# A fused chain of six blocks on one core: edges of a graph layer evened out over the partitions, 17 fixed chunks without read-ahead, and value weights made mean-free

## The edit

**Edges.** After the counting has read the keys, columns 192 to 319 of the sorted keys are written to DRAM (`even_dram`) and read back by 32 DMAs. DMA n gives partition p the four columns 4n to 4n + 3 of partition p + n, so each partition receives pieces of 32 partitions. The 128 columns are sorted again, starting from runs of 4: 25 stages of two VectorE instructions, placed three or four a block in the last attending `window_turn`. `take_even` copies the result back and counts. The count that GpSimd reduces is therefore made later, and the reduction stands behind the last `gather_made`. 17 chunks are fixed, without a fetch of an 18th; the loop behind them starts at column 272, and its turns (`late_turn`) have no read-ahead.

**Retention.** `wv` has 128 columns, not 256; VectorE subtracts the mean over each head's 16 columns from it once at the start. `row_mean` and `center` are gone, and the squares are taken straight from GpSimd's `divide`. A mix writes 16 rows a head; the rest of the bank is zeroed once by one matmul.

```diff
+FIXED = 17
+EVEN_AT, EVEN, EVEN_RUN = 192, 128, 4
-        MEAN_AT, VAR_AT, WO_AT = (13, 21, 29, 5), (17, 25, 1, 9), (7, 15)
+        VAR_AT, WO_AT = (17, 25, 1, 9), (7, 15)
@@ sync, behind the loop over load_next and store_last @@
+            region = keys[0][:, EVEN_AT:EVEN_END]
+            sp.wait_ge(cnt_taken, 1)
+            sp.dma_start(even_dram[0:P * EVEN].rearrange("(p n) -> p n", n=EVEN), region).then_inc(even_out, 16)
+            sp.dma_start(even_dram[P * EVEN:].rearrange("(p n) -> p n", n=EVEN), region[0:EVEN // EVEN_RUN, :])\
+                .then_inc(even_out, 16)
+            sp.wait_ge(even_out, 32)
+            for n in range(EVEN // EVEN_RUN):
+                at = n * (EVEN + EVEN_RUN)
+                sp.dma_start(even[:, 0, n * EVEN_RUN:(n + 1) * EVEN_RUN],
+                             even_dram[at:at + P * EVEN].rearrange("(p n) -> p n", n=EVEN)[:, 0:EVEN_RUN])\
+                    .then_inc(edges_in, 16)
@@ tensor @@
-                    last = pe.matmul(banks[:, 6 + V_AT[n] % 2, s * 256:(s + 1) * 256], x_head[:, blk * P:(blk + 1) * P], wv[:],
+                    last = pe.matmul(banks[:, 6 + V_AT[n] % 2, s * P:(s + 1) * P], x_head[:, blk * P:(blk + 1) * P], wv[:],
-                    last = pe.matmul(banks[ROWS * j:ROWS * (j + 1), 4, :],
-                                     v_sb[:, a, head * ROWS:(head + 1) * ROWS], p_slots[r % 2][:, j, :],
+                    last = pe.matmul(banks[ROWS * j:ROWS * j + KD, 4, :],
+                                     v_sb[:, a, head * KD:(head + 1) * KD], p_slots[r % 2][:, j, :],
-            def row_mean(m, p):
-                pe.wait_ge(o_ready, m * PASSES + (p + 1))
-                pe.matmul(banks[:, 7, :], mean_16[:], o_sb[:, p, :], start=True, stop=True).then_inc(hn_mean, 1)
+            for n in range(IMAGES * AHEAD * CHUNK, FIXED * CHUNK, 2):
+                edge_pair(n, 0)
             with pe.Fori(0, TURNS - 1) as outer:
-                with pe.If((outer + 1) * (TURNS * CHUNK) < plain):
+                with pe.If(outer * (TURNS * CHUNK) + FIXED * CHUNK < plain):
@@ scalar @@
-                act.wait_ge(hn_centered, m * PASSES + (p + 1))
+                act.wait_ge(o_ready, m * PASSES + (p + 1))
@@ vector @@
-            def center(m, p):
-                dve.wait_ge(hn_mean, m * PASSES + (p + 1))
-                dve.tensor_tensor(o_sb[:, p, :], o_sb[:, p, :], banks[:, 7, :], ALU.subtract).then_inc(hn_centered, 1)
+            once(dve.tensor_reduce(wv_mean[:], by_head, AX.X, ALU.add))
+            once(dve.tensor_scalar(wv_mean[:], wv_mean[:], 1.0 / KD, None, ALU.mult))
+            dve.tensor_tensor(by_head, by_head, wv_mean[:].unsqueeze(2).broadcast_to([P, HEADS, KD]), ALU.subtract)\
+                .then_inc(wv_centered, 1)
+            def even_stage(n):
+                phase, dist_log = even_stages[n]
...
+                dve.tensor_tensor(vo[:, 0], vi[:, 0], far, ALU.min).then_inc(sort_step, 1)
+                dve.tensor_tensor(out, vi[:, 0], far, ALU.max).then_inc(sort_step, 1)
+            def take_even():
+                made = even[:, len(even_stages) % 2]
...
+                once(dve.tensor_copy(keys[0][:, EVEN_AT:EVEN_END], made))
+                once(dve.tensor_scalar(even[:, (len(even_stages) + 1) % 2], made, float_of_bits(CLAMPED_KEY), None, ALU.is_lt,
+                                       ALU.add, accum_out=counts[:, 2:3]))
+                once(dve.tensor_scalar(counts[:, 2:3], counts[:, 2:3], float(EVEN_AT), None, ALU.add))
+                once(dve.scalar_tensor_tensor(counts[:, 0:1], counts[:, 0:1], float(EVEN_END), counts[:, 0:1], ALU.is_gt, ALU.mult))
+                dve.tensor_tensor(counts[:, 0:1], counts[:, 0:1], counts[:, 2:3], ALU.max).then_inc(cnt_step, 1)
+                    if even_up:
+                        for n in range(k * len(even_stages) // BLOCKS, (k + 1) * len(even_stages) // BLOCKS):
+                            even_stage(n)
+            before = window_turn(IMAGES - 1, 1, True, True, False, before - VECF, even_up=True)
+            take_even()
+            def late_turn(turn):
+                go = Chain(dve, vecC, turn + IMAGES, VECC)
+                for n in range(FIXED, FIXED + AHEAD):
+                    c, s = turn * AHEAD + n, n % AHEAD
+                    prepare(c, s, go)
+                    attend(c, s, turn * (32 * CHUNK) + 32 * CHUNK * (n // AHEAD + 1), go)
+                    dve.wait_ge(spread, c * CHUNK)
+                    weigh(c, s, go)
+                    spread_columns(c, s, range(CHUNK))
+                go.close()
             with dve.Fori(0, IMAGES) as turn:
                 edge_turn(turn)
+            for c in range(IMAGES * AHEAD, FIXED):
+                spread_columns(c, c % AHEAD, range(CHUNK))
```

More of the change, by code:

```diff
@@ L966, in _ @@
             with pool.Fori(0, TURNS - 1) as outer:
-                with pool.If((outer + 1) * (TURNS * CHUNK) < plain):
+                with pool.If(outer * (TURNS * CHUNK) + FIXED * CHUNK < plain):
                     with pool.Fori(0, TURNS // AHEAD) as inner:
[L969 to L972, removed]
+                        turn = outer * (TURNS // AHEAD) + inner
+                        with pool.If(turn * (AHEAD * CHUNK) + FIXED * CHUNK < plain):
+                            fetch(turn * AHEAD + FIXED, 1)
+                            fetch(turn * AHEAD + (FIXED + 1), 0)
         @block.tensor
@@ L1164, in _ @@
             pe.wait_ge(qk_used, 8)
+            pe.wait_ge(wv_centered, 1)
             project_v(0, 0)
@@ L1176, in _ @@
             pe.wait_ge(weights_in, 16 * WEIGHT_DMAS)
+            pe.wait_ge(zero_ready, 2)
+            pe.matmul(banks[:, 4, :], zeros16[:, 0:P], zeros16[:], start=True, stop=True)
             score(0, 0)
@@ L1519, in _ @@
                     edge_pair(n, turn)
+            for n in range(IMAGES * AHEAD * CHUNK, FIXED * CHUNK, 2):
+                edge_pair(n, 0)
             with pe.Fori(0, TURNS - 1) as outer:
-                with pe.If((outer + 1) * (TURNS * CHUNK) < plain):
+                with pe.If(outer * (TURNS * CHUNK) + FIXED * CHUNK < plain):
                     with pe.Fori(0, TURNS // AHEAD) as inner:
-                        turn = outer * (TURNS // AHEAD) + inner + TURNS // AHEAD
-                        with pe.If(turn * (AHEAD * CHUNK) < plain):
+                        turn = outer * (TURNS // AHEAD) + inner
+                        with pe.If(turn * (AHEAD * CHUNK) + FIXED * CHUNK < plain):
                             for n in range(0, AHEAD * CHUNK, 2):
-                                edge_pair(n, turn)
+                                edge_pair(FIXED * CHUNK + n, turn)
             with pe.Fori(0, REST) as outer:
@@ L1927, in _ @@
             with act.Fori(0, TURNS - 1) as outer:
-                with act.If((outer + 1) * (TURNS * CHUNK) < plain):
+                with act.If(outer * (TURNS * CHUNK) + FIXED * CHUNK < plain):
                     with act.Fori(0, TURNS // AHEAD) as inner:
-                        turn = outer * (TURNS // AHEAD) + inner + TURNS // AHEAD
-                        with act.If(turn * (AHEAD * CHUNK) < plain):
-                            for s in range(AHEAD):
-                                edge_weights(turn * AHEAD + (s + 1))
+                        turn = outer * (TURNS // AHEAD) + inner
+                        with act.If(turn * (AHEAD * CHUNK) + FIXED * CHUNK < plain):
+                            for n in range(AHEAD):
+                                edge_weights(turn * AHEAD + (FIXED + n))
             act.wait_ge(acc_step, 1)
@@ L2506, in take_features, with window_turn @@
                 last.then_inc(gat_ready, 1)
-            def window_turn(b, s, leave, attend, enter, chained, count=False, stage=None):
+            def window_turn(b, s, leave, attend, enter, chained, count=False, stage=None, even_up=False):
                 go = Chain(dve, vecF, b, VECF)
@@ L2659, in _ @@
                 edge_turn(turn)
+            for c in range(IMAGES * AHEAD, FIXED):
+                spread_columns(c, c % AHEAD, range(CHUNK))
             with dve.Fori(0, TURNS - 1) as outer:
-                with dve.If((outer + 1) * (TURNS * CHUNK) < plain):
+                with dve.If(outer * (TURNS * CHUNK) + FIXED * CHUNK < plain):
                     with dve.Fori(0, TURNS // AHEAD) as inner:
-                        turn = outer * (TURNS // AHEAD) + inner + TURNS // AHEAD
-                        with dve.If(turn * (AHEAD * CHUNK) < plain):
-                            edge_turn(turn)
+                        turn = outer * (TURNS // AHEAD) + inner
+                        with dve.If(turn * (AHEAD * CHUNK) + FIXED * CHUNK < plain):
+                            late_turn(turn)
             with dve.Fori(0, REST) as outer:
```

76 lines of the change are left out of this document (35 added, 41 removed).

## The program it belongs to

```
x = x + L0_conv(group_norm(x))            # retention over 1024 positions, 8 heads of 16
x = x + L1_conv(group_norm(x))            # quantised 3x3 convolution
t = t + L2_attn(ln(t)); t = t + L2_ffn(ln(t))   # windowed scan; 16 experts, top 2
t = t + L3_attn(ln(t)); t = t + L3_ffn(ln(t))   # windows of 32; graph attention + 4 experts

# L0_conv, after q and k are rotated
vr  = (xf @ Wv.T) in 8 heads of 16
qk  = (qr @ kr.T) * mask ; den = clip(sum|qk|, 1, 50000) ; out = (qk / den) @ vr
out = (out - mean16(out)) / sqrt(var16(out) + 1e-5) * ln_g + ln_b   # over the 16 of a head
out = gelu(out) @ Wo.T

# L3_ffn, graph part: 524288 random edges (src, dst), each drawn below 32768
h = x @ W_gat (16 values a node); a_src, a_dst = 4 values a node each
e = leaky_relu(a_src[src] + a_dst[dst]) ; ee = exp(e - shift)
agg[dst] = sum ee * h[src] / sum ee      # then layer norm, top 2 of 4 gates, 4 experts
```

## Baseline

| | |
|---|---|
| median of three runs | 3769.55 us |
| the profiled execution's own time | 3775.7 us |
| its span, first to last instruction | 3773.8 us |
| TensorE busy, mean granted clock | 2954.0 us, 0.861 of full |
| VectorE, ScalarE, GpSimd busy | 2536.7, 1744.0, 1606.6 us |
| edge matmuls (line 1498) | 2240, 526.0 us busy |
| indirect gathers (line 959) | 672, 691.7 us busy |

### One profiled run, no edit

How to read it: one execution, slowest core, us unless ns; L and a number is a source line. 1 busy time by engine, 2 the same in 40 slices (tenths; PEclk the granted TensorE clock), 3 DMA queues, 4 the chain that set the end, 5 groups by cost and what they waited for, 6 DMA issues and landing times. The chain is left out here.

```text
span 3773.8 us, 52148 instructions
## 1 busy us (share of the span) xinstructions
PE 2954.0 (78%) x14491; PEld 1342.0 (36%) x14491; DVE 2536.7 (67%) x4309; ACT 1744.0 (46%) x3385; POOL 1606.6 (43%) x1296
## 2 busy tenths in 40 slices
PE   5999999999994675477635778888799999876638
PEld 1222222222221233366523566666344443322212
DVE  4887887887882776999968766666244445544467
ACT  2887788788883554255423444445422222100000
POOL 1121121121100155699975222320477777777700
PEclk9999999999996666699966776777899999988858
DMA  8345235335311122476630010100211111001115
GB/s 262 81 136 154 58 130 162 66 118 164 83 66 63 54 80 79 140 230 208 213 97 21 29 32 30 39 21 24 69 39 41 35 35 30 19 5 5 4 56 211
DMA packets 236637, 319.91 MB, mean 85 GB/s; under 512 B 51788, under 2 KB 172684, under 8 KB 235928
## 3 DMA queue, kind: packets, MB, share of 16 engines
q1 hardware_dynamic: 206744, 296.77, 25.6%
q0 software_dynamic: 29696, 20.97, 3.1%
HBM read 170.95 MB, written 146.67 MB: 84 GB/s over the span
## 5 line engine op out<-in xcount | busy, mean ns | idle before, releaser
L1498 PE MATMUL banks<-arena 128*128 128x512 bf16 x2240 | 526.0, 388 | 105.5 <-DVE arena L2631 105.4
L959 POOL DMA_INDIRECT arena<-dst_dram,edges_now x336 | 345.9, 1029 | 102.4 <-issue 100.6
L959 POOL DMA_INDIRECT arena<-src_dram,edges_now x336 | 345.8, 1029 | 99.5 <-issue 97.4
L2148 DVE TENSOR_TENSOR arena<-banks,arena 128x512 f32<-128x512 f32 x512 | 317.5, 682 | 96.2 <-PE banks L1005 73.9
L1498 PEld LDWEIGHTS banks<-arena 128*128 128x128 bf16 x2240 | 217.6, 100 | 414.9 <-DVE arena L2631 115.9
L2148 DVE TENSOR_TENSOR keys<-banks,arena 128x512 f32<-128x512 f32 x512 | 317.5, 682 | 60.9 <-PE banks L1005 37.8
L913 POOL TENSOR_TENSOR arena<-arena 128x256 f32<-128x256 f32 x144 | 342.9, 2416 | 16.7 <-ACT arena L1808 16.5
L1686 ACT ACTIVATE arena<-arena 128x512 f32<-128x512 f32 x512 | 287.7, 619 | 130.6 <-DVE arena L2148 88.5
L2386 DVE TENSOR_TENSOR keys<-keys 128x2048 f32<-128x2048 f32 x132 | 343.6, 2642 | 1.9
L1005 PE MATMUL banks<-arena 96*128 96x512 bf16 x1024 | 282.8, 390 | 34.0 <-DVE arena L2148 31.6
L1686 ACT ACTIVATE keys<-keys 128x512 f32<-128x512 f32 x512 | 280.9, 616 | 53.5 <-PE banks L1028 46.7
(11 more groups left out here) (412 smaller groups left out, 5983.7 us busy)
## 6 DMA issues: line engine op xcount, KB each, us to landing
sorted_dram<-zeros SPq DMA_DIRECT2D x8, 8192.0 KB, 29.2
arena<-in_w SPq DMA_DIRECT2D x150, 384.0 KB, 4.0
arena<-parts_dram SPq DMA_DIRECT2D x192, 128.0 KB, 4.8
experts_dram<-keys SPq DMA_DIRECT2D x64, 256.0 KB, 2.1
keys<-experts_dram SPq DMA_DIRECT2D x8, 2048.0 KB, 8.5
parts_dram<-nodes SPq DMA_DIRECT2D x16, 768.0 KB, 3.3
slot_out_dram<-zeros SPq DMA_DIRECT2D x8, 1280.0 KB, 32.0
arena<-sorted_dram SPq DMA_DIRECT2D x150, 64.0 KB, 3.2
```

Source lines behind the costliest of these rows:

```text
L959: pool.indirect_dma_start(to[:, s, t, :], None, table[:, :], bass.IndirectOffsetOnAxis(edges_now[:, s, n, t:t + 1].bitcast(U32), 0)).then_ ...
L1498: pe.matmul(banks[:, bank, :], still[:, at + u, first * LOWS:(first + 8) * LOWS], hot[:, at + u, :], start=False, stop=False, skip_group_c ...
L2148: dve.tensor_tensor(p_slots[r % 2][:, j, :], banks[:, j, :], table[:, PER_GROUP * g + j, at:at + HALF], ALU.mult).then_inc(masked, 1)
```

## On the chip

Faster: a run takes 3.9% less time than it did.

The changed kernel takes 3622.44 us (median; 3618.42 to 3624.34), the kernel before 3772.64 us in the same measurement. The ratio is 0.961 with a 95% interval of 0.9593 to 0.9627. The forecast was 3588, its range 3560 to 3626. The time lies in the range, but close to its upper end, outside the likeliest case's own range (3564 to 3612), and close to the rival "the retention part gives nothing" (3626). So the first question is in which stage the missing 34 us stand. Ratios and intervals in this document leave out one execution, of `b_pad224`, which took 5052.53 us at a granted clock of 0.693.

What follows compares the result with a forecast made beforehand. Retention was taken as bound by TensorE, the edge stage by chunks to fetch. Terms -144.9 - 3.4 - 38 + 4.8 = -181.5 gave 3594.2 for the profiled execution, 3588 us for the median; range 3560 to 3626.

Steps and rivals of the forecast that it cites:

- likeliest case: Whole kernel: the change works as forecast, 3588 us with its own range 3564 to 3612; chance 0.74.
- the retention part gives nothing: Rival in retention: ScalarE's and VectorE's groups hold the rounds, TensorE only waits longer; 3626 us, chance 0.12.
- Edge stage: Edge chunks: chunks 17 to 19 go, chunk 16 is last with eight pairs 3.47 us apart; -144.9 us.
- The walk: TensorE behind the edge matmuls: 27 untaken loop steps, not 32, at 0.67 us each; -3.4 us.
- The sorting: VectorE in the last attending window turn: 25 added stages, partly hidden in waits, plus `take_even`; +4.8 us.
- The reload of the keys: Store and 32 DMAs behind the last window blocks: in by about 2549 with 58 us of cover, costing nothing.
- Retention: Retention stage: less TensorE work, 5.2 us a turn, 41 us in eight turns, less 3 for clock; -38 us.
- r = 13: Retention round whose row mean goes: ScalarE nearly continuous, so only 0.35 us saved, the rest becoming TensorE's wait.
- value projections: Retention, four a turn, each narrowed: 0.53 us saved apiece, 2.1 us a turn.
- round 21: Retention round where VectorE is the late engine: its own `center` goes, saving 0.59 us a turn.
- the loss of clock that I allowed for twice: Retention: new TensorE gaps lower the clock, some 1.5 us a dip; two dips in the stage, 3 us.

Runs made afterwards that it cites:

- b_pad224: Kernel before with 224 no-operation instructions at the start of TensorE's program, which the build left out, so a repeat of the kernel before; 3771.88 us.
- edges_only: Kernel before with only the edge part of the change (evening out, 17 fixed chunks, no read-ahead); 3624.27 us, ratio 0.9625.
- ret_wait64: Kernel before with only the retention part, plus 64 satisfied waits (32 instructions) behind TensorE's first matmul; 3719.94 us against 3766.62, ratio 0.987.
- a_wait192: Changed kernel with 192 satisfied waits (96 instructions) behind TensorE's first wait; 3600.28 us, ratio to the kernel before 0.9557.

## Afterwards

### Why the prediction was right, and what it missed

**Edge stage: right, by its own steps.** Chunk 16 stayed where it was, was fetched without anything new ahead of it, and its eight pairs kept their step of 3.46 to 3.47 us, at a granted clock of 1.00. -144.9 forecast, -144.7 measured. The count of edges per partition held, with 272 columns enough.

**The walk: direction right, size off.** -3.4 forecast (27 steps of 0.67 us), 21.46 to 20.40 measured, -1.1. A step at 0.67 was a mean over 6 inner and 26 outer ones; the 27 that are left take 20.40 / 27 = 0.76 each. If the outer steps cost the same before, the 6 inner ones took 0.3 us each; this is an estimate, and no run shows an inner step alone.

**The sorting: total about right, parts wrong.** +4.8 forecast, +4.8 by the middles of five profiles and five, 4.2 by the first two alone, 2.5 by `edges_only`. I took 0.52 us a stage. In the changed kernel minimum and maximum of a stage do not wait for each other, and a stage takes 0.40:

```profile
2596.36 0.23 DVE L2433 TENSOR_TENSOR keys<-keys 128x64 f32<-128x64 f32 x1
2596.50 0.22 DVE L2434 TENSOR_TENSOR keys<-keys 128x64 f32<-128x64 f32 x1
2596.75 0.23 DVE L2433 TENSOR_TENSOR keys<-keys 128x64 f32<-128x64 f32 x1
```

25 stages are 10.0 us, not 13.0. And they filled the waits less well: those for the exponentials fell from 9.0 us to 3.2, not to 1:

```profile
DVE mx L2479 <- ACT arena L1871: 3.2, 5, 0.7
```

10.0 - 5.8 + about 1 for `take_even` is 5.2, near the 4.8. Two errors of some 3 us cancelled, which is luck.

**The reload of the keys: right.** SyncE issued the 32 DMAs from 2514.94 to 2529.98, the first stage began at 2591.82, and it shows no wait in front:

```profile
2510.66 0.42 SPq L779 DMA_DIRECT2D even_dram<-keys  x1
2514.94 15.04 SPq L784 DMA_DIRECT2D keys<-even_dram  x32
...
2591.82 0.22 DVE L2433 TENSOR_TENSOR keys<-keys 128x64 f32<-128x64 f32 x1
```

**Retention: the saved work was about right in total, and a term is missing.** Where the loop stays loaded the part gives 42.5 us (38 forecast). That is 5.3 a turn, where I had summed 5.2, though not from the same rounds. In `ret_wait64` against before, the three rounds behind a row mean at r = 5, 13 and 29 give 1.2 us each in every turn that has the row mean, so r = 13 gave more than the 0.35 forecast; two of the value projections give 0.4 each, the others little; round 21, where `center` was, takes 0.5 to 1.2 us more in most turns and not 0.59 less; and two rounds that ran behind a stall before (11 and 25) are 1.3 to 1.7 us shorter in some turns, unchanged in others, and once 1.5 us longer. So the agreement of the totals is in part luck. What makes round 21 dearer is the clock. Round 21 of turn 3, before and in `ret_wait64` (columns as in the earlier trace rows):

```profile
556.15:560.84 4.69, 4.69 (x22) 0.79 (x22) 3.62 (x9) 3.92 (x7) 2.13 (x1) 0.64 0.00 0
```

```profile
539.42:545.00 5.58, 5.58 (x22) 0.86 (x21) 3.29 (x9) 3.73 (x7) 2.13 (x1) 0.53 0.00 0
```

TensorE runs the same 22 matmul instructions and is busy for the whole of both stretches; the granted clock is 0.64 in the one and 0.53 in the other. In the two turns where it was granted 0.77 and 0.73, the round was shorter than before. So the loss of clock that I allowed for twice in the stage came in five of the eight turns.

The step that failed is the one by which a turn's savings go into the time: I priced each instruction that goes or stays, and not the place that the remaining ones move to. Ahead of the loop and in it the change takes instructions away, the loop starts 32 instructions earlier, and the body no longer stays loaded. The missing term is 4 jumps back by 7.3 us, +29 us (1170.19 - 1140.96, the last stores of retention in the changed kernel and in `ret_wait64`). Four more profiles with the changed retention and its loop in the same place end it at 1170.9 to 1179.0, so the term is 29 to 38 us.

That the time still lies in the stated range is luck: the range reached up to 3626 only to take in the rival "gives nothing", and nothing in it stood for a reload. So the time 3622 fits the number of that rival and disproves its reason. It said that ScalarE and VectorE hold the rounds; in a turn of the loop ScalarE is busy for 109.88 of 140.5 us and TensorE for 127.32, and TensorE's new idle time is at the jump. One of my readings was loose: the stretch of 128.0 us is not one turn, as I wrote. A turn of the kernel before takes 139.80 us, with TensorE busy for 132.32 and the clock at 0.95, as this pair of stretches shows (first before, then after; columns as in the earlier trace rows):

```profile
475.70:615.50 139.80, 132.32 (x725) 32.76 (x721) 110.30 (x188) 110.71 (x181) 23.67 (x16) 0.95 0.41 116
```

```profile
465.00:605.50 140.50, 127.32 (x717) 30.94 (x713) 108.24 (x185) 109.88 (x182) 23.65 (x16) 0.93 0.40 114
```

The sum did not rest on that length. These two rows already hold the finding: TensorE has 5 us less to do, and the turn is not shorter.

The Trainium skill has a rule that bears on it, "Runtime: NRT & Kernel Launch", section "Instruction fetch mechanics": instructions are streamed in blocks of 16 KiB, one after the other, and a taken branch whose target is not in what is held makes the engine fetch it first. The trace agrees on the size of a block (88 packets of queue 8 are 1.44 MB) and on the stall. It does not agree with the window of two such blocks that the same section of the Trainium skill gives: by its 256 instructions a block, the 725 matmul and 721 weight-load records of a turn of the kernel before fill more than five, and yet the jump back loaded nothing. How many instructions TensorE holds no run here measured, and why this body stays in one place and not in the other is settled only as far as the shifts go: 32 and 96 instructions later it stays, 224 later in the kernel before it goes.

The clock, which I weighed against the change, played a small part: behind each of the four stalls one mix ran in 1.82 to 1.91 us and not 1.05, which is inside the 7.3 us, and round 21 lost the 0.5 to 1.2 us named above.

### What to carry to other kernels

Compare the instruction queues' packets of two profiles stretch by stretch: a large loop that stays loaded can stop doing so when the code ahead of it changes (here 32 instructions decided it), and each jump back then costs microseconds that no count of work shows. When a gain is missing, line up the same round of every turn, and ask first whether the bad turns are those that end in a jump. A chain of loop steps whose conditions are never true cost 0.67 to 0.76 us a step here, on the engine that the tail waited for; put it under one condition.

### What the runs showed of the hardware

- A jump back into a loop body that was not held cost TensorE in most cases two waits of 1.3 to 3.4 us and a mix at a lower granted clock, 7.3 us in all in the changed kernel and 5 to 9 for single jumps (the rounds around it took 16.9 to 20.7 us where they take 11.8 or 12.2); when it was held, no gap.
- In the window stage, loading instructions cost nothing visible. Between the first and the fifth store of results `a_wait192` loaded 18 packets of 16 KB and the changed kernel 3, and the stage lasted 351.0 and 351.1 us. TensorE waits for other engines there: in the kernel before 44.8 us for line 2431 of VectorE alone.
- 96 and 224 instructions that only check a satisfied semaphore delayed the start by 8.3 and 22.5 us, some 0.09 to 0.10 us each.
- Mixes with 16 columns a head take no longer than those with 32 did: eight instructions in 1.05 and 1.06 us, which at the price of the earlier trace rows is four at a time.
- The window stage of kernels with the same instructions there lasted from 334.0 to 352.7 us, with the granted clock between 0.73 and 0.76. This is as large as some of the effects in question, and it is not explained. In the six kernels that have both parts of the change it lasted 351.0 or 351.1 us each time; the spread is among the others.
